# Tables by relation: two row tiles of 64 features in place of one matmul over 128 padded rows

## The edit

`ht` now has the features of even blocks on partitions 0 to 63 and those of odd blocks on 64 to 127, so one transpose turns two blocks and there are 25 of them instead of 50. The weights are loaded twice, once to each half of the partitions, and the two clears with zeros are gone. For each pair of blocks TensorE waits until both PSUM buffers are free, each emptied by both engines, and then issues six matmuls over 64 rows, alternately on the lower rows into buffer 0 and on the upper rows into buffer 1. The copies out of PSUM, the ring of output buffers and the stores stay as they were.

```diff
@@ -1712,16 +1712,16 @@
     wide = RELS * D
     part = wide // 3
     RING = 4
-    lots = [(b0, min(4, NB - b0)) for b0 in range(0, NB, 4)]
+    lots = [(n0, min(2, NB // 2 - n0)) for n0 in range(0, NB // 2, 2)]
     with Mem(nc, tag) as t:
         ws = t.sb("ws", [P, RELS, D])
-        ht = t.sb("ht", [P, NB * P])
+        ht = t.sb("ht", [P, NB // 2, P])
         out = [t.sb(f"out{r}", [P, wide]) for r in range(RING)]
-        tp = [t.ps(f"tp{q}", [D, 4, P]) for q in TWO]
+        tp = [t.ps(f"tp{q}", [P, 2, P]) for q in TWO]
         ps = [t.ps(f"ps{q}", [P, wide]) for q in TWO]
         blocks = table.rearrange("(b p) f -> p b f", p=P)
         sem = lambda name: net.sem_again("table_" + name)
-        weights_loaded, cleared = sem("weights_loaded"), sem("cleared")
+        weights_loaded = sem("weights_loaded")
         turned = [sem(f"turned{q}") for q in TWO]
         tp_free = [sem(f"tp_free{q}") for q in TWO]
         done, done_too, ps_free_s, ps_free_v = (sem(x) for x in ("done", "done_too", "ps_free_s", "ps_free_v"))
@@ -1734,7 +1734,9 @@
             @block.sync
             def _(sp):
                 with nc.allow_non_contiguous_dma("weights by relation, once"):
-                    sp.dma_start(ws[0:D, :, :], w.rearrange("r d f -> d r f")).then_inc(weights_loaded, 16)
+                    for n in TWO:
+                        sp.dma_start(ws[n * D:(n + 1) * D, :, :], w.rearrange("r d f -> d r f")
+                                     ).then_inc(weights_loaded, 16)
                 sp.sem_inc(out_free, RING)
                 sp.sem_inc(out_free_too, RING)
                 sp.sem_inc(ps_free_s, 2)
@@ -1763,29 +1765,30 @@
                 for i, (b0, some) in enumerate(lots):
                     pe.wait_ge(tp_free[i % 2], 1).then_inc(tp_free[i % 2], -1)
                     for k in range(some):
-                        ins = pe.transpose(tp[i % 2][:, k, :], h[:, b0 + k, :], net.ident[:, :])
+                        ins = pe.transpose(tp[i % 2][:, k, :], h[:, 2 * (b0 + k):2 * (b0 + k) + 2, :]
+                                           .rearrange("p b d -> p (b d)"), net.ident[:, :])
                     ins.then_inc(turned[i % 2], 1)
-                pe.wait_ge(weights_loaded, 16).then_inc(weights_loaded, -16)
-                pe.wait_ge(cleared, 2).then_inc(cleared, -2)
+                pe.wait_ge(weights_loaded, 32).then_inc(weights_loaded, -32)
                 for q in TWO:
                     pe.wait_ge(tp_free[q], 1).then_inc(tp_free[q], -1)
-                for b in range(NB):
-                    pe.wait_ge(ps_free_s, 1).then_inc(ps_free_s, -1)
-                    pe.wait_ge(ps_free_v, 1).then_inc(ps_free_v, -1)
+                for n in range(NB // 2):
+                    pe.wait_ge(ps_free_s, 2).then_inc(ps_free_s, -2)
+                    pe.wait_ge(ps_free_v, 2).then_inc(ps_free_v, -2)
                     for c in range(3):
-                        ins = pe.matmul(ps[b % 2][:, c * 512:(c + 1) * 512], ht[:, b * P:(b + 1) * P],
-                                        ws[:, 8 * c:8 * c + 8, :].rearrange("d r f -> d (r f)"), start=True, stop=True)
-                    ins.then_inc(done, 1)
+                        for half in TWO:
+                            rows = slice(half * D, (half + 1) * D)
+                            ins = pe.matmul(ps[half][:, c * 512:(c + 1) * 512], ht[rows, n, :],
+                                            ws[rows, 8 * c:8 * c + 8, :].rearrange("d r f -> d (r f)"),
+                                            start=True, stop=True)
+                            if c == 2:
+                                ins.then_inc(done, 1)
 
             @block.vector
             def _(v):
-                v.memset(ws[D:P, :, :], 0.0).then_inc(cleared, 1)
-                v.memset(ht[D:P, :], 0.0).then_inc(cleared, 1)
                 for i, (b0, some) in enumerate(lots):
                     if i % 2 == 0:
                         v.wait_ge(turned[0], 1).then_inc(turned[0], -1)
-                        v.tensor_copy(ht[0:D, b0 * P:(b0 + some) * P],
-                                      tp[0][:, 0:some, :].rearrange("d k e -> d (k e)")).then_inc(tp_free[0], 1)
+                        v.tensor_copy(ht[:, b0:b0 + some, :], tp[0][:, 0:some, :]).then_inc(tp_free[0], 1)
                 for b in range(NB):
                     v.wait_ge(done_too, 1).then_inc(done_too, -1)
                     v.wait_ge(out_free_too, 1).then_inc(out_free_too, -1)
@@ -1796,8 +1799,7 @@
                 for i, (b0, some) in enumerate(lots):
                     if i % 2:
                         s.wait_ge(turned[1], 1).then_inc(turned[1], -1)
-                        s.copy(ht[0:D, b0 * P:(b0 + some) * P],
-                               tp[1][:, 0:some, :].rearrange("d k e -> d (k e)")).then_inc(tp_free[1], 1)
+                        s.copy(ht[:, b0:b0 + some, :], tp[1][:, 0:some, :]).then_inc(tp_free[1], 1)
                 for b in range(NB):
                     s.wait_ge(done, 1).then_inc(done, -1)
                     s.sem_inc(done_too, 1)
```

## The program it belongs to

```python
def _rel_graph_conv(h, src, dst, rel, W):
    n = h.shape[0]
    hw = jnp.einsum('nd,rdh->nrh', h, W)
    msgs = hw[src, rel]
    agg = jax.ops.segment_sum(msgs, dst, num_segments=n)
    deg = jax.ops.segment_sum(jnp.ones((src.shape[0],), h.dtype), dst, num_segments=n)
    agg = agg / jnp.maximum(deg, 1.0)[:, None]
    return jax.nn.relu(agg)
h = _rel_graph_conv(h, src, dst, rel, W1)
h = _rel_graph_conv(h, src, dst, rel, W2)
```

## Baseline

| | |
|---|---|
| median of three runs | 12631.5 us |
| profiled execution: its own time / its span | 12627.11 us / 12625.6 us |
| PE (matmul) busy | 7066.3 us, 56% of the span |
| DVE (VectorE) busy | 6571.8 us, 52% |
| ACT (ScalarE) busy | 2670.8 us, 21% |
| POOL (GpSimd) busy | 8118.4 us, 64% |
| mean granted TensorE clock | 0.709 |

### One profiled run, no edit

The page is one execution under the profiler, slowest core; times in us unless marked ns, Lnnn a source line. Parts: engine busy times, 40 slices in busy tenths (PEclk is TensorE's granted clock), DMA queues, the critical chain, the costliest instruction groups (busy, mean ns, idle before and its releaser), DMA issues. The chain is left out here.

```text
span 12625.6 us, 143297 instructions
## 1 busy us (share of the span) xinstructions
PE 7066.3 (56%) x29033; PEld 4892.1 (39%) x29033; DVE 6571.8 (52%) x9566; ACT 2670.8 (21%) x5123; POOL 8118.4 (64%) x8162
## 2 busy tenths in 40 slices
PE   5477777777777776015555725333333533333398
PEld 4344444444444443005554213333333333333243
DVE  6588888888888887559998011111111111111212
ACT  0255555555555554101110001000000100000000
POOL 0377777777777776477777644777776477777600
PEclk9788888888888888556666966555555655555599
DMA  1355555555555556626665823111111311111176
GB/s 20 81 154 154 153 154 154 155 152 152 155 155 153 153 155 130 22 61 196 195 195 192 376 86 131 26 26 26 26 26 33 131 26 26 26 26 26 30 262 235
DMA packets 1020785, 1463.64 MB, mean 116 GB/s; under 512 B 507950, under 2 KB 723470, under 8 KB 1001729
## 3 DMA queue, kind: packets, MB, share of 16 engines
q1 hardware_dynamic: 635506, 1077.46, 27.5%
q0 software_dynamic: 284800, 382.51, 12.0%
q10 hardware_dynamic: 100368, 2.41, 0.9%
HBM read 947.67 MB, written 513.96 MB: 116 GB/s over the span
## 5 line engine op out<-in xcount | busy, mean ns | idle before, releaser
L1606 POOL DMA_INDIRECT l2s_got<-rel_d,all_grel x3232 | 3073.9, 951 | 1402.5 <-issue 863.0
L1623 PE MATMUL l2s_ps<-l2s_got,l2s_oh 128*128 128x65 f32 (+1 forms) x6464 | 1469.9, 420 | 2574.9 <-DMA l2s_got<-rel_d,all_grel 2574.9
L1623 PEld LDWEIGHTS l2s_ps<-l2s_got,l2s_oh 128*128 128x128 f32 x6464 | 1406.0, 330 | 2639.5 <-issue 2639.5
L896 PE MATMUL edge_z<-edge_w,edge_feats 128*128 128x512 f32 x3232 | 2008.2, 707 | 583.7 <-PEq L893 569.4
L1644 DVE TENSOR_TENSOR l2s_oh<-l2s_iota,all_dloc 128x1024 f32<-128x1024 f32 x404 | 494.7, 1225 | 3524.4 <-DVEq L1649 3524.0
L816 POOL DMA_INDIRECT rows_d<-edge_rows,edge_place x1624 | 1706.1, 1051 | 701.1 <-issue 491.6
L1306 POOL DMA_INDIRECT count_d<-counts_list_val,counts_list_idx x1568 | 1662.3, 1060 | 541.9 <-issue 515.6
L808 POOL DMA_INDIRECT edge_gath<-h_d,edge_idx x1624 | 1618.1, 996 | 494.9 <-issue 494.9
L1413 PE MATMUL at_ps<-at_msg,at_oh 128*128 128x128 f32 x3520 | 738.3, 395 | 695.8 <-PEq L1409 695.8
L899 PE MATMUL edge_z<-edge_products,edge_oh_dstT 128*128 x3232 | 1102.2, 427 | 0.0
L899 PEld LDWEIGHTS edge_z<-edge_products,edge_oh_dstT 128*128 128x128 f32 x3232 | 703.0, 218 | 955.5 <-issue 955.5
(11 more groups left out here) (398 smaller groups left out, 8355.7 us busy)
## 6 DMA issues: line engine op xcount, KB each, us to landing
at_rows<-rows_d SPq DMA_DIRECT2D x444, 528.0 KB
count_d<-edge_zero SPq DMA_DIRECT2D x202, 994.0 KB
l1s_cnt<-count_d SPq DMA_DIRECT2D x49, 3136.0 KB, 16.3
ch_cnt<-count_d SPq DMA_DIRECT2D x49, 1600.0 KB, 6.4
rel_d<-l2t_out SPq DMA_DIRECT2D x100, 768.0 KB, 3.2
ch_cnt<-count_d SPq DMA_DIRECT2D x49, 1536.0 KB, 6.1
edge_drow<-loc_d SPq DMA_DIRECT2D x203, 256.0 KB
edge_lrow<-low_d SPq DMA_DIRECT2D x203, 256.0 KB
```

What stands on the lines that cost most here:

```text
L896: pe.matmul(z[p % 2][:, t, :], feats[q][:, j * P:(j + 1) * P], w[:, :], start=True, stop=False, skip_group_check=True)
L1606: pool.indirect_dma_start(out=got[k % RING][:, j, 0:cols], out_offset=None, in_=table, in_offset=bass.IndirectOffsetOnAxis(ap=index[:, w:w ...
L1623: ins = pe.matmul(ps_flat[:, bass.ds(blocks[j], wide)], oh[q][:, j, :], got[r][:, j, 0:wide], start=False, stop=True, skip_group_check=True)
```

## On the chip

New time over old: 1.0063, so slower.

The changed kernel takes 12707.72 us (median; 12706.27 to 12712.15) against 12631.4 us: a ratio of 1.0063, 95% interval 1.0047 to 1.0079. It is 76 us slower.

What follows compares the result with a forecast made beforehand. TensorE was taken to set the pace where the change acts. Pairs of 3.0 + 2.0 + 0.6 = 5.6 us add about 18 us, the shorter preparation saves 19 us; these cancel, giving 12635 us, range 12600 to 12770 us.

Steps and rivals of the forecast that it cites:

- no change: Whole kernel: time within 0.2% of the kernel before, chance 0.45.
- slower: Whole kernel: slower by over 0.2%, chance 0.40.
- The halves of the array work side by side: TensorE matmuls of a pair: from 5.23 us to about 2.6 us, 3.0 us if the records overlap only partly.
- With both buffers taken, nothing hides the copies; a pair comes to 5.6 us at full clock: Each pair of blocks: 3.0 + 2.0 + 0.6 = 5.6 us, 0.35 us more than before, about 18 us over 50 pairs.
- The signals: Around the two ScalarE copies of each pair: estimated at 0.6 us.
- Two ScalarE copies lie in each pause: After a pair's matmuls: two ScalarE copies of 1.01 us each follow, with nothing hiding them.
- The preparation goes from 19.7 to 10 us, 19 us saved in all: Weights' load to first matmul: 19.7 us becomes about 10 us without clears and with half the transposes and copies.
- The longer pairs and the shorter preparation cancel: Both tables: about 18 us more in the pairs against 19 us saved in the preparation, all on the path.
- The likeliest case: Whole kernel: the two changes cancel, giving 12635 us.
- The strongest way to the slower side: at half clock a pair takes 7.8 us, 12760 us in all: Pairs at half clock, or with halves in turn: about 5.2 + 2.6 = 7.8 us, 130 us more in all.

## Looking back

### Why the prediction was right or wrong

The prediction named 12635 us as the likeliest time, with 12600 to 12770 us around it, and gave "no change" 0.45 and "slower" 0.40. The kernel takes 12707.7 us, 76 us slower than before: inside the range, but by the way that the prediction held for the slightly less likely one, and 73 us from its likeliest number. The range reached that far because of the slower case that is told last below.

The main cause of the outcome is TensorE's clock, which fell because TensorE now pauses in every pair of blocks. The matmuls of a pair need both PSUM buffers, so TensorE stands still while they are emptied; the clock granted in this stretch went from 1.00 to 0.74. With the same waits and the pauses filled by matmuls whose results nobody reads, the clock was 1.00, a pair took 5.47 us instead of 7.14, and the kernel took 12637.7 us. The clock thus cost 70 of the 76 us. What is left is the pause itself against the shorter preparation: 6 us by that run, whose interval against the kernel before (0.9995 to 1.0014) doesn't tell it from nothing. Both losses hang on the wait for both buffers: with a wait for each buffer by itself the clock was 1.00 too and the kernel took 12596.9 us.

- **The halves of the array work side by side.** Right. At full clock the six matmuls of a pair took 2.85 us, against 5.23 us for two blocks over padded rows. In the Trainium skill, "TensorE: Matmul & The Clock Gate", the section "The mechanism" says that matmuls on different row groups overlap in the array; the weight loads in twos and the 2.85 us agree.
- **With both buffers taken, nothing hides the copies; a pair comes to 5.6 us at full clock.** Right in mechanism and nearly in size: 5.47 us with the pauses filled. The signals, put at 0.6 us, took 0.67 us in the changed kernel: 0.22 us from the burst to the first copy and 0.45 us from the last copy to the next burst. That the wait does it, and not the order of the matmuls, is shown by two runs whose matmuls did all of the lower half and then all of the upper half: with a wait for each buffer by itself the kernel took 12596.9 us, with the wait for both 12729.3 us.
- **Two ScalarE copies lie in each pause.** Right, but less of the time hangs on them than their length. With half of the columns copied the two took 1.07 us instead of 1.93, 0.86 us less, and the kernel became only 0.54 us faster for each pair (12680.9 us). The rest went to the sync engine, which gives the buffers back and issues the stores: with the halved copies, which start 0.48 us apart instead of 0.92, its two stores of a pair were still issued 0.80 us apart, against 0.92. This is read from the trace and was not tested by a run of its own.
- **The preparation goes from 19.7 to 10 us, 19 us saved in all.** The direction was right, the size too large: it takes 12.4 us in each table and saves 14.5 us in all. TensorE was granted 0.50 in it, where the longer one had 0.66; what share of the miss that is stays open.
- **The longer pairs and the shorter preparation cancel.** This is the step that failed. At full clock they do cancel: the run with filled pauses is at 1.0004 of the time before (0.9995 to 1.0014). The likeliest case took that clock for granted, and it wasn't: 0.74 was granted, which cost 70 us.
- **The strongest way to the slower side: at half clock a pair takes 7.8 us, 12760 us in all.** This is what happened, at part of its size. The clock fell to half for part of the bursts only (0.74 on average), a pair took about 7.1 us, and the excess was 76 us instead of 130. The 130 us also leave out what the preparation saves; with the 19 us forecast for it the sum would have been 12742 us. The prediction had the two stretches with low clocks before it, 0.82 at 55% busy and 0.60 at 57% busy, and gave a clock that falls too little weight. The section "What's actually happening" of the same page of the Trainium skill says that the throttled state is the default and activity releases it; the trace agrees, with 0.50 in the changed kernel's preparation and 0.98 for the whole stretch with filled pauses.

### What to carry to other kernels

When matmuls are made to run side by side, count the PSUM buffers that they hold together: if a group takes all of them, the copies no longer hide, and a faster TensorE is turned into waiting. Then ask what clock the new rhythm of work and pauses will be granted; a stretch that ran without pauses at 1.00 can lose more by that than by the pauses. Here, with each half waiting for its own buffer, the saving on the preparation and the short overlap of the halves stayed, and the kernel was 0.3% faster than before (12596.9 us).

### What was not expected of the hardware

- The busy share does not tell the clock. With the wait for both buffers kept and the halves in turn, TensorE was busy for 124 of 160 us (0.78) in bursts of 5.5 to 7.2 us with pauses of 1.75 us, and the granted clock was 0.69. In the changed kernel it was busy for 111 of 177 us (0.63) with pauses of 2.6 us, and the clock was 0.74. With each half waiting for its own buffer it was busy for 85 of 95 us (0.89) with pauses of 0.46 us, and the clock was 1.00. In the kernel before, 61 of 110 us (0.55) in another stage had 0.82.
- Two row tiles overlap even when they aren't interleaved. Three float32 matmuls on the lower 64 rows and then three on the upper took 4.10 us at full clock, where their twelve records one after the other would take 12 x 0.43 = 5.2 us.
